# Dummy passes, an earlier running sum and later tables in the prologue of a decoder layer

### What is the reference?

```python
x = x + mamba(layernorm(x))        # the step that the change touches
x = x + (0.6 * sigmoid(si + sj) + 0.4 * layernorm(x))
x = x + moe(layernorm(x))          # 7 routed experts (top 2) and a shared one

# mamba: 32 heads of 8 channels, state 64, chunks of 128 tokens
xBC, z, a = split(u @ W_in.T)      # 256 + 2*32*64, 256, 32 columns
xBC = causal_conv4(xBC)            # 4 taps and a bias per channel
x, B, C = split(xBC)
dt = softplus(a)
cum = cumsum(-dt, over each chunk)
decay = exp(where(tril, cum[q] - cum[k], -inf))
y = ((C @ B.T) * decay) @ x + C * exp(cum) @ carried_state
y = y + D * x
out = (y * silu(z + z_bias)) @ W_out.T
```

### What was edited?

Three moves. TensorE runs 24 products of the identity with itself into a bank not yet in use, before its first transpose. On VectorE the softplus end and the running sum come ahead of the second unit's three taps. On GpSimd the constant rows of `cr[0]` are written after D times x instead of ahead of the split of `cum`, and the SyncE queue waits for them before it loads pair 2's rows.

```diff
@@ SyncE, loop over pairs
+                if n == 1:
+                    sp.wait_ge(cr0_done, 1)
                 if n < PAIRS:
                     load_cum(n + 1, 1 - q)
@@ GpSimd
-            for q, a in ((1, 1), (0, 0), (0, 1)):
-                link(pool.tensor_copy(cr[q][a][STEPS:ROWS, :, :, :], rows_wide()))
-                last_one = pool.tensor_copy(cr[q][a][0:STEPS, :, :, :], steps_wide(a))
-                if (q, a) != (0, 1):
-                    link(last_one)
-            last_one.then_inc(const_done, 1)
+            link(pool.tensor_copy(cr[1][1][STEPS:ROWS, :, :, :], rows_wide()))
+            pool.tensor_copy(cr[1][1][0:STEPS, :, :, :], steps_wide(1)).then_inc(const_done, 1)
             pool.wait_ge(const_done, 3)
...
             ins.then_inc(y_init, 1)
 
+            pool.wait_ge(y_init, 1)
             pool.wait_ge(dt_done, 1)
             pool.memset(bd_raw, 0.0).then_inc(bd_zeroed, 1)
+
+            pool.wait_ge(bd_zeroed, 1)
+            for a in range(2):
+                link(pool.tensor_copy(cr[0][a][STEPS:ROWS, :, :, :], rows_wide()))
+                last_one = pool.tensor_copy(cr[0][a][0:STEPS, :, :, :], steps_wide(a))
+                if a == 0:
+                    link(last_one)
+            last_one.then_inc(cr0_done, 1)
+            pool.wait_ge(cr0_done, 1)
 
             pool.wait_ge(x_read, 4)
             copy_x(1, 1)
@@ VectorE
             other_taps(0, 0, 0)
-            other_taps(0, 0, 1)
 
             dve.wait_ge(sp_done, 1)
             dve.scalar_tensor_tensor(out=dts[:], ...).then_inc(dt_done, 1)
             dve.wait_ge(dt_done, 1)
             dve.tensor_tensor_scan(cum[:], ...).then_inc(cum_done, 1)
+            other_taps(0, 0, 1)
             other_taps(0, 0, 2)
@@ TensorE
             pe.wait_ge(const_done, 1)
+            keep_warm(7, ident[:], 24)
             turn_w(0, 0, 0, lambda: None)
```

More of the change, by code:

```diff
@@ L214, in decoder_layer @@
         const_chain, const_done = sem("const_chain"), sem("const_done")
-        cr1_done, cpart_chain = sem("cr1_done"), sem("cpart_chain")
+        cr1_done, cr0_done, cpart_chain = sem("cr1_done"), sem("cr0_done"), sem("cpart_chain")
         dve_chain, act_chain = sem("dve_chain"), sem("act_chain")
```

### Where does the old version spend its time?

One profiled execution on the slowest core, in us unless ns is written; L12 is line 12 of the kernel. 1 busy time (PEld: TensorE's weight loads), 2 busy tenths in 40 slices (PEclk: granted clock), 3 DMA queues, 4 the chain that ended last, 5 costly groups with the idle time before them and its releaser, 6 DMA issues.

```text
span 406.9 us, 8800 instructions
## 1 busy us (share of the span) xinstructions
PE 388.3 (95%) x2975; PEld 285.9 (70%) x2975; DVE 332.7 (82%) x564; ACT 228.1 (56%) x422; POOL 176.5 (43%) x208
## 2 busy tenths in 40 slices
PE   2999999999999999998999999799999999999996
PEld 1777666666666666665656577568888888888886
DVE  5797999999999999898989848738958659696685
ACT  7657455554565555558876641584554545546441
POOL 3897411101111011105536750235586755867561
PEclk9999999999999999999999999999999999999999
DMA  6302221322201221015131150000112020200003
GB/s 199 97 8 52 65 60 25 98 58 62 59 22 47 59 62 59 17 51 138 47 105 43 49 159 10 2 0 2 44 35 77 2 78 5 73 2 0 2 1 105
DMA packets 35932, 21.13 MB, mean 52 GB/s; under 512 B 17048, under 2 KB 33760, under 8 KB 35904
## 3 DMA queue, kind: packets, MB, share of 16 engines
q1 hardware_dynamic: 35904, 20.78, 18.5%
HBM read 18.13 MB, written 1.31 MB: 48 GB/s over the span
## 4 chain that ended last, share of the span: by engine, by line
PE 71%; DVE 16%; ACT 5%; issue 3%; POOL 2%; DMA 1%; DVEq 0%; SPq 0%; ACTq 0%; POOLq 0%
PE bank L1273 21%; PE bank L1249 9%; PE bank L1239 8%; PE bank L1467 8%; PE bank L1242 4%; PE bank L1387 4%; PE bank L1455 4%; DVE conv L1011 4%; PE bank L1475 2%; PE bank L1259 2%; PE bank L1414 2%; DVE conv L1218 2%; POOL el L648 1%; DVE xres L1197 1%; DVE stats L954 1%
## 5 line engine op out<-in xcount | busy, mean ns | idle before, releaser
L1011 DVE SCALAR_TENSOR_TENSOR conv<-bank,taps,conv 128x510 f32<-128x510 f32 (+2 forms) x204 | 150.8, 745 | 20.7 <-ACT conv L687 15.8
L1273 PE MATMUL bank<-uth,parts 128*128 128x512 f32 x272 | 96.6, 411 | 0.3 <-DVE conv L1011 0.2
L687 ACT ACTIVATE conv<-bank,tap_b,taps 128x512 f32<-128x512 f32 x68 | 52.9, 778 | 59.1 <-PE bank L1273 59.1
L561 POOL TENSOR_TENSOR ce<-conv,ecx 128x512 f32<-128x512 f32 x15 | 19.4, 1295 | 122.1 <-DVE conv L1011 121.8
L1273 PEld LDWEIGHTS bank<-uth,parts 128*128 128x128 f32 x272 | 51.1, 188 | 14.4 <-DVE conv L1011 3.4
L643 POOL TENSOR_TENSOR ul<-conv,uh 128x512 fp32r<-128x512 f32 x32 | 42.9, 1359 | 38.7 <-ACT uh L912 25.7
L648 POOL TENSOR_TENSOR el<-conv,parts 128x512 fp32r<-128x512 f32 x30 | 44.3, 1502 | 30.3 <-ACT parts L924 30.3
L1273 PE MATMUL bank<-utl,parts 128*128 128x512 f32 x136 | 56.4, 415 | 0.0
L1206 DVE CAST uh<-conv 128x512 fp32r<-128x512 f32 x28 | 25.9, 966 | 22.5 <-ACT conv L908 22.1
L1094 DVE SCALAR_TENSOR_TENSOR g<-dec,bank 128x512 f32<-128x512 f32 x64 | 40.8, 679 | 0.0
L1467 PEld LDWEIGHTS bank<-conv 64*128 64x128 f32 x512 | 31.1, 187 | 13.2 <-issue 11.8
(11 more groups left out here) (204 smaller groups left out, 725.3 us busy)
## 6 DMA issues: line engine op xcount, KB each, us to landing
w_raw<-in_L_attn_W_in_dram SPq DMA_DIRECT2D x17, 256.0 KB, 3.2
ecx<-ecum_dram SPq DMA_DIRECT2D x32, 128.0 KB, 3.0
ew_raw<-in_L_ffn_Wup_dram SPq DMA_DIRECT2D x7, 256.0 KB, 2.9
ew_raw<-in_L_ffn_Wgate_dram SPq DMA_DIRECT2D x7, 256.0 KB, 3.2
ew_raw<-in_L_ffn_Wdown_dram SPq DMA_DIRECT2D x7, 256.0 KB, 4.2
xres<-in_x_dram SPq DMA_DIRECT2D x2, 512.0 KB, 4.1
out_dram<-xres SPq DMA_DIRECT2D x4, 256.0 KB, 2.3
yi<-yev SPq DMA_DIRECT2D x56, 16.0 KB, 1.8
```

The source lines that it names most:

```text
L687: act.activation(conv[q][:, j, HALF * h:HALF * (h + 1)], bank[u % 2][:], ACT.Identity, bias=tap_b[q][:, j:j + 1], scale=taps[q][:, j, TAPS ...
L1011: dve.scalar_tensor_tensor(out=dst[:, :, d:SEQ], in0=src[:, :, 0:SEQ - d], scalar=taps[q][:, j, TAPS - 1 - d:TAPS - d], in1=dst[:, :, d:SE ...
L1273: ins = pe.matmul(bank[u % 2][:], w, x_t, start=(i == 0), stop=(i == 3 * KD - 1))
```

### How long did it take before?

| what | value |
|---|---|
| time, median of 3 runs (lowest to highest) | 408.76 us (408.66 to 410.18) |
| the profiled execution: its time, its span | 408.65 us, 406.9 us |
| busy, share of the span: PE, DVE, ACT, POOL | 95%, 82%, 56%, 43% |
| chain that ended last, share of the span: PE, DVE, ACT | 71%, 16%, 5% |
| TensorE's first instruction; end of the prologue's products | 7.17 us; 37.4 us |
| longest wait of TensorE for VectorE's taps, 16 to 36 us | 0.23 us, at 26.87 us |

### Faster or slower?

The edit hardly moved the run time (-0.36%).

The changed kernel takes 407.9 us (median of 20 runs, 407.23 to 408.95) against 408.73 us (20 runs, 408.51 to 411.3); the ratio is 0.9964, 95% interval 0.9952 to 0.9975. Executions of either kernel gather at two times (8 of 20 of before took 410.18 us or more, 3 of 20 of the changed kernel 408.89 to 408.95 us), which is why the ratio shows more than the 0.83 us (0.2%) between the medians; without these the means are 408.64 and 407.77 us, 0.87 us apart. The profiled executions differ by 0.7 us of span (406.9 and 406.2 us).

A forecast was written before the change was run, and what follows sets the result against it. From about 10 to 35 us the prologue was taken to run at TensorE's pace. Gains of 1.1 us (passes) and 0.2 us (running sum), about 1.3 us, gave 407.5 us, range 406.6 to 408.8 us.

The forecast's parts named there:

- the running sum: VectorE in the prologue: the sum goes into its 1.16 us of waiting, and TensorE's 0.23 us wait goes; 0.2 us.
- the dummy passes: TensorE's start: token transposes end about 1.6 us sooner, first projection at 13.7 us instead of 14.8 us; gain 1.1 us.
- the tables: GpSimd: four copies of 1.89 us move behind D times x; nearly 6 us of waiting goes, but gives nothing.
- the clock gain fails: TensorE's start: the loss case in which the faster pace from the passes does not come; about 408.5 us.
- the step that failed: TensorE's start: passes fit between the identity (1.5 us) and the weights' landing (7.2 us).
- the way to slower: GpSimd later by 3 us or more, TensorE stands at the first product with xp; about 410.9 us; slower 0.07.
- just in time: GpSimd to TensorE: the pair's x operands come at about 40.6 us, their first use at about 40.8 us.

### Why was the prediction right in its number and wrong in its terms?

The forecast was 407.5 us, a gain of 1.3 us of which 1.1 us should come from the dummy passes, 0.2 us from the running sum and nothing from the tables. The time came out at 407.9 us, a gain of 0.83 us by the medians. The main cause is the pair of running sum and tables, which took away a wait of TensorE: without the dummy passes the change took 407.89 us against 408.63 us, while the 24 passes alone took 408.63 us against 408.63 us. That the number came out inside the range is luck: the term that made up 1.1 of the 1.3 us gave nothing, as in the loss that the prediction named for the case that "the clock gain fails" (408.5 us), and the terms put at 0.2 us and at nothing gave 0.74 us.

**The passes do not fit in front of the weights (the step that failed).** The prediction took it that 24 passes end before the weights land at about 7 us, so that the token transposes run at TensorE's faster pace and the first projection starts 1.1 us sooner. They ended at 9.72 us. Each call is two TensorE instructions (48 for 24 calls), which start 0.21 us apart up to 6.9 us and 0.11 us apart behind it. The profile of the changed kernel by stretches (from:to, length, PE busy, instructions that touch the stretch, PEclk, DMA share, GB/s):

```profile
2.00:3.00 1.00, 1.00 (x6) 1.00 0.90 245
...
6.00:7.00 1.00, 1.00 (x8) 1.00 1.10 366
7.00:8.00 1.00, 1.00 (x12) 1.00 1.02 180
```

So the weights were transposed at 9.6 us instead of 7.2 us, ScalarE's first cast of them moved from 9.54 to 10.20 us and VectorE's first remainder (the low part of the transposed tokens, which the first projection needs) from 12.39 to 13.00 us. This took back what the faster token transposes won (1.97 us instead of 3.67 us for 16). With 18 passes they ended at 7.89 us, the first remainder started at 12.12 us and the first projection at 13.55 us, near the 13.7 us that I had worked out. That kernel took 407.25 us against 408.63 us. The mechanism was right, the number of passes too high for it, and the term too large even then. It counted from 14.8 us, where the chain puts the end of the transposes, while the first projection of the kernel before started at 14.58 us. With 18 passes it starts 0.80 us sooner, measured from VectorE's first normalisation, and the time is 0.64 us under that without passes (407.25 against 407.89 us).

**The wait of 0.23 us was worth 0.5 us.** At 26.87 us TensorE stood 0.23 us for VectorE's taps, and the prediction put the removal of this wait by the earlier running sum at 0.2 us. But the six passes of the projection behind the wait also took 1.63 us, against the 1.37 us that the same six take in the changed kernel without a gap, because the overlap with the passes ahead is lost. Removing the wait saved both, 0.49 us.

**The tables do give something.** The prediction said that GpSimd's new order gives nothing, because the exponents did not wait for it. But its table copies held up VectorE's scan, the instruction that makes the running sum: it took 1.30 us beside them, 0.69 us without them, even in its old place, and 2.06 us when the scan alone was moved and started early in a copy. With the tables moved alone the taps at 35.76 us came 0.37 us sooner, though time was lost behind them. In the kernel before the copy at 22.09 us ended at 23.98 us and the scan at 24.51 us; with the sum moved alone the copy ended at 22.08 us and the scan at 22.63 us; so the scan ends 0.53 to 0.55 us after the running copy ends. VectorE's taps beside the copies kept the 0.76 us that each of them takes without. The Trainium skill ("SBUF — State Buffer", section "Who interferes with whom") says that a VectorE instruction with two SBUF inputs contends with a GpSimd instruction that reads SBUF. Its section "SBUF: two separate sides" says that whichever of the two starts first has the shared pair of ports for the whole instruction, while the other is blocked. The scan has two such inputs, the taps take one input from PSUM, and the rows agree, but for the scan being done 0.53 to 0.55 us behind the copy where it takes 0.69 us alone.

**Neither half gave a gain on average alone.** With the running sum moved alone the time did not change (ratio 1.000, 0.998 to 1.002); in the profiled execution the scan of 2.06 us made TensorE stand 0.40 us for the second unit's taps. Two of its 12 executions were nevertheless quicker than any of the kernel before, so this half may pay where the scan falls late in a copy; that is not shown. With the tables moved alone the kernel took 413.16 us: `cum`, the running sum, was late, GpSimd handed over the pair's x operands at 44.5 us, and TensorE stood 2.77 us. This is the way to slower that the prediction named (GpSimd late by 3 us or more, about 410.9 us); it left out that TensorE's granted clock falls to 0.50, the level of 1.2 GHz, after such a gap. In the whole change the early sum lets GpSimd begin its split at 20.6 us instead of 24.2 us, and the operands arrive at 41.2 us for a product at 41.4 us. The prediction had 40.6 and 40.8 us, "just in time": this step held. The product itself reads only `xp`, ready 2.7 us ahead of `xs` in the whole change and with the tables alone; TensorE waits for `xs` because the semaphore for both is raised behind it. Raising one behind `xp` was not tried.

**Left open.** A part of the executions of nearly every kernel takes about 1 to 3 us more, and what brings it on was not found: no such execution of the kernel before, of the 24 passes alone, of the change without passes or of that with 18 passes was profiled. The granted clock gives a hint. All 16 of them in the whole change and in those three kernels read a mean of 0.995 or 0.996, and so does the profiled execution with the tables alone, whose trace has one stretch at 0.50, 3.4 us long, behind the 2.77 us stand. An estimate: 0.004 to 0.005 of 408 us is 1.6 to 2.0 us, and with 18 passes the long executions lie 1.6 us above the others. One such fall in each would fit, but no run shows where it is. It is not all: three of the nine long executions of the kernel before that ran beside these three kernels read 1.000.

### What carries over to other kernels?

Dummy work that is to wake an engine must end before anybody waits for the real work behind it: count its instructions at the slow pace, and look at who reads the first result. Here 24 calls held up ScalarE's first cast by 0.66 us and gained nothing; 18 ended at 7.89 us, a little after the weights had landed (6.8 to 7.6 us in the executions without passes), held up nobody and gained 0.6 us (407.25 us against 407.89 us without any). A move of one engine's work is to be checked for what runs beside it on the others and for who waits for what comes behind it; two moves that give nothing or lose when alone can pay together, so try each alone before calling one of them the cause. A short wait of TensorE in front of long products can cost more than its length (0.49 us for one of 0.23 us here). Where one semaphore stands for two results, the consumer waits for the later one, whichever it reads.

### What was not expected of the hardware?

A call of a 128x128 f32 product of the identity shows up as two TensorE instructions (48 for 24 calls), a transpose of the same shape as one (16 for 16). With passes running since 1.6 us, TensorE's instructions closed up from 0.21 to 0.11 us between starts when the granted clock rose, at 5.81, 6.86 or 7.14 us in three traces, and the faster pace outlasted 1.04 us of idle time; after 2.77 us of idle time its granted clock went to 0.50. Of a scan and a table copy that meet, both pay: the scan ends 0.53 to 0.55 us behind the copy that was running, and the copy that starts before the scan is over is lengthened, from 1.89 to 2.16 or 2.17 us.
